# Ternary weights rounded on the scalar engine, weight sums on the vector engine, and one queue for the hidden activations

**Trace summary.** The page is one execution under the profiler, slowest core; times in us unless marked ns, Lnnn a source line. Parts: engine busy times, 40 slices in busy tenths (PEclk is TensorE's granted clock), DMA queues, the critical chain, the costliest instruction groups (busy, mean ns, idle before and its releaser), DMA issues.

```text
span 2122.4 us, 36632 instructions; the slowest of 8 cores (2101.2 to 2122.4 us)
## 1 busy us (share of the span) xinstructions
PE 1900.3 (90%) x11650; PEld 1134.3 (53%) x11650; DVE 1444.6 (68%) x2031; ACT 715.7 (34%) x1590; POOL 678.4 (32%) x1087
## 2 busy tenths in 40 slices
PE   3798999999999999889976979999889989998988
PEld 2675677777777766666663334443334433433433
DVE  4427455657888878877864757777666766777664
ACT  3213556643333322222213413333333322333330
POOL 2002111224444456667561332222212222222211
PEclk9999999999999999999998989999999999999999
DMA  9943666644335433343347864343344444333333
GB/s 193 166 85 108 159 170 192 198 132 123 107 114 145 125 124 111 108 130 112 93 129 156 180 145 88 65 80 62 74 86 90 90 88 87 81 52 66 80 76 80
DMA packets 412351, 241.25 MB, mean 114 GB/s; under 512 B 351104, under 2 KB 356224, under 8 KB 410752
## 3 DMA queue, kind: packets, MB, share of 16 engines
q1 hardware_dynamic: 238592, 118.54, 22.4%
q0 software_dynamic: 19968, 70.01, 13.6%
q10 hardware_dynamic: 153600, 50.36, 12.1%
HBM read 169.35 MB, written 61.87 MB: 109 GB/s over the span
## 4 chain that ended last, share of the span: by engine, by line
PE 34%; DVE 18%; ACTq 12%; issue 12%; POOL 9%; DMA 8%; ACT 5%; SPq 2%; DVEq 1%; POOLq 0%
PE psG L981 12%; ACTq L362 12%; PE psG L1116 7%; PE psO L1144 5%; PE psO L992 4%; PE psBU L1116 3%; DVE H L1489 2%; DMA w<-w13T 2%; DMA TQ<-f1T 2%; ACT H L903 2%; DVE H L1302 2%; POOL TO L578 1%; DVE PRE L1463 1%; DVE XO L1522 1%; SPq L440 1%
## 5 line engine op out<-in xcount | busy, mean ns | idle before, releaser
L981 PE MATMUL psG<-ZT,w 128*128 128x256 bf16 x5376 | 630.3, 279 | 65.2 <-DVE GV L1246 52.0
L981 PEld LDWEIGHTS psG<-ZT,w 128*128 128x128 bf16 x5376 | 533.0, 100 | 156.0 <-issue 75.1
L1116 PE MATMUL psG<-f1q,XA 128*128 128x512 fp8e4 x1536 | 364.9, 395 | 68.9 <-DVE PRE L1463 53.2
L903 ACT ACTIVATE H<-PRE 128x512 f16<-128x512 f32 x256 | 158.2, 618 | 544.0 <-issue 483.5
L1116 PEld LDWEIGHTS psG<-f1q,XA 128*128 128x128 f16 x1536 | 152.9, 100 | 266.0 <-issue 98.4
L992 PE MATMUL psO<-w2sb,GV 128*128 128x512 bf16 x1256 | 276.1, 379 | 0.0
L1472 DVE TENSOR_REDUCE MX<-H 128x1 f32<-128x512 f16 x256 | 174.8, 683 | 144.5 <-ACT H L903 140.5
L787 ACT ACTIVATE GS<-psG 128x256 bf16<-128x256 f32 x352 | 132.5, 380 | 413.4 <-PE psG L981 405.5
L1246 DVE TENSOR_TENSOR GV<-GS,psG 128x256 bf16<-128x256 bf16 x336 | 138.9, 415 | 173.5 <-ACT GS L787 169.7
L1144 PE MATMUL psO<-f2q,AB 128*128 128x512 fp8e4 x1024 | 232.6, 381 | 11.6 <-DVE XO L1522 9.2
L683 POOL TENSOR_SCALAR R<-MR 128x1 f32<-128x1 f32 x32 | 18.6, 582 | 657.0 <-DVE MR L1481 656.9
(11 more groups left out here) (118 smaller groups left out, 2028.8 us busy)
## 6 DMA issues: line engine op xcount, KB each, us to landing
X<-x SPq DMA_DIRECT2D x32, 512.0 KB, 4.5
xoh<-X SPq DMA_DIRECT2D x32, 512.0 KB, 4.5
TQ<-f1T ACTq DMA_DIRECT2D x64, 256.0 KB, 4.4
TQ<-f2T ACTq DMA_DIRECT2D x64, 256.0 KB, 3.7
TQ<-f1T POOLq DMA_DIRECT2D x64, 256.0 KB, 3.7
TQ<-f2T POOLq DMA_DIRECT2D x64, 256.0 KB, 3.5
AB<-H SPq DMA_DIRECT2D x256, 64.0 KB, 2.3
AB<-H ACTq DMA_DIRECT2D x256, 64.0 KB, 4.4
```

The costliest lines, as they stand in the source:

```text
L903: e.activation(out=H[i % 2][:, g * 512:(g + 1) * 512], in_=PRE[n % 4][:], func=AF.Gelu).then_inc(a_h, 1)
L981: mm = e.matmul(psG[n % 3][0:fsz, k * TT:(k + 1) * TT], w13[:, at:at + fsz], ZT[:, c, :], start=(c == 0), stop=(c == NC - 1))
L1116: mm = e.matmul(PS6[n % 4][:], xa(i, ch), f1q[:, g, ch, :], start=(ch == 0), stop=(ch == NC - 1))
```

**Starting point.**

- time, median of 3 runs: 2118.26 us (2116.06 to 2251.9)
- the profiled execution's own time: 2123.91 us
- its span, slowest core: 2122.4 us (2101.2 to 2122.4 over the cores)
- TensorE (PE) busy: 1900.3 us, 90%
- VectorE (DVE) busy: 1444.6 us, 68%
- ScalarE (ACT) busy: 715.7 us, 34%
- GpSimd (POOL) busy: 678.4 us, 32%
- granted TensorE clock by core: 0.96 to 0.975 of full speed

**Computes.**

```python
def act_quant(x):
    scale = 127.0 / jnp.clip(jnp.max(jnp.abs(x), axis=-1, keepdims=True), 1e-05)
    q = jnp.clip(jnp.round(x * scale), -128.0, 127.0) / scale
    return x + jax.lax.stop_gradient(q - x)

def weight_quant(w):
    scale = 1.0 / jnp.clip(jnp.mean(jnp.abs(w)), 1e-05)
    q = jnp.clip(jnp.round(w * scale), -1.0, 1.0) / scale
    return w + jax.lax.stop_gradient(q - w)

def bitlinear(x, w, b):
    xq = act_quant(rmsnorm(x))
    wq = weight_quant(w)
    return jnp.einsum('bsd,fd->bsf', xq, wq) + b

x = x + _L0_attn_ref(_layernorm(x, axis=-1), ...)   # state space, then SwiGLU
y = _layernorm(x, axis=-1)
h = jax.nn.gelu(bitlinear(y, w1, b1), approximate=False)   # w1: 4096 x 1024
x = x + bitlinear(h, w2, b2)                               # w2: 1024 x 4096
```

**Change tried.** ScalarE takes part in making the weights ternary: VectorE clips a piece to plus or minus the scale in one instruction, and ScalarE, one slice later, multiplies by the reciprocal scale and adds a large constant, and then takes the constant off again into fp8. VectorE forms the four weight sums that GpSimd formed; GpSimd is left with the loads and stores of pieces. The pieces have other places among the slices of a tile. SyncE issues the moves of H for both blocks of a pair, ScalarE none; VectorE rounds the second block's H after product A12 and not after S2. In the last tile of the first layer SyncE issues the bias and the first group of f1q ahead of the stores of the quantized x, and groups 1 to 4 ahead of the loads of x. The rearrangement of x for the last three tiles moves into the first three pairs of the second layer.

```diff
--- before.py
+++ after.py
...
+        def load_b1():
+            q.wait_ge(p_val, NG * (NT - 1) + 5)
+            e.dma_start(out=B1T[:], in_=brow(b1d, F2)).then_inc(d_b1, 16)
+
+        def load_f1(g, fs):
+            q.wait_ge(p_val, NG * (NT - 1) + fs)
+            for i in range(4):
+                q.wait_ge(d_ts[i], F1_STORED[i])
+            part = f1h[g].rearrange("a r t -> (a r) t")
+            for k in range(4):
+                e.dma_start(out=f1q[32 * k:32 * (k + 1), g].rearrange("p (c e) t -> p c (e t)", e=2),
+                            in_=part[256 * k:256 * (k + 1)].rearrange(
...
+            if t == NT - 1:
+                load_b1()
+                load_f1(0, 5)
             for b in range(2):
                 store_xq(t - 1, b)
-            if t > 1:
-                for b in range(2):
-                    turn_xq(t - 2, b)
             if t == NT - 1:
-
+                for g in range(1, 5):
+                    load_f1(g, 9)
                 q.wait_ge(v_z, 2 * NT)
                 for i in range(3):
                     load_xa(i)
-                q.wait_ge(p_val, NG * t + 5)
-                e.dma_start(out=B1T[:], in_=brow(b1d, F2)).then_inc(d_b1, 16)
-                for g in range(8):
-                    q.wait_ge(p_val, NG * t + (5 if g == 0 else 9 if g < 5 else 13))
-                    for i in range(4):
-                        q.wait_ge(d_ts[i], F1_STORED[i])
-                    part = f1h[g].rearrange("a r t -> (a r) t")
-                    for k in range(4):
-                        e.dma_start(out=f1q[32 * k:32 * (k + 1), g].rearrange(
-                                        "p (c e) t -> p c (e t)", e=2),
-                                    in_=part[256 * k:256 * (k + 1)].rearrange(
-                                        "(c w e) t -> w c (e t)", c=4, e=2)).then_inc(d_f1[g], 16)
+                for g in range(5, 8):
+                    load_f1(g, 13)
+            elif t > 1:
+                for b in range(2):
+                    turn_xq(t - 2, b)
...
+        def load_ab(i):
+            p, b = divmod(i, 2)
+            q.wait_ge(v_hs, i + 1)
+            if p >= 2:
+                q.wait_ge(p_dn, 7 * (p - 1))
+            dst = AB[p % 2][b][:].rearrange("p h c t e -> p (h c) (t e)")
+            src = H[b][:].rearrange("p (k c n) -> p k c n", k=4, n=64)
+            for a in range(4):
+                for k in range(4):
+                    e.dma_start(out=dst[32 * k:32 * (k + 1), :, 64 * a:64 * (a + 1)],
+                                in_=src[32 * a:32 * (a + 1), k]).then_inc(d_ab[p % 2][b], 16)
...
-        q.wait_ge(v_tn, NPC)
+        q.wait_ge(a_tb, NPC)
         e.dma_start(out=B2T[:], in_=brow(b2d, D)).then_inc(d_b2, 16)
-        load_ab(e, q, 0)
+        load_ab(0)
         load_xa(3)
         for b in range(2):
             store_xo(NT - 1, b)
-        for b in range(2):
-            turn_xq(NT - 2, b)
+        load_ab(1)
         for b in range(2):
             store_xq(NT - 1, b)
         for b in range(2):
             q.wait_ge(d_xo[2 + b], 16 * (NT // 2))
         for b in range(2):
-            turn_xq(NT - 1, b)
+            q.wait_ge(d_xq[b], 16 * NT)
         for i in range(2):
             load_xo(i)
...
-                load_ab(e, q, i)
+                load_ab(i)
+                load_ab(i + 1)
+            if p <= 3:
+                for b in range(2):
+                    turn_xq(NT - 4 + p, b)
...
         def store_b(i):
+            q.wait_ge(a_tb, i + 1)
             e.dma_start(out=weight_part(i), in_=RB[i % 4]).then_inc(d_ts[i % 4], 16)
 
-        def sum_2(quad, W, a, b):
-            if quad or W in (T3, T4):
-                q.wait_ge(g_tt, SUM_AT(quad, W))
+        def store_t(quad, W):
+            q.wait_ge(v_tt, SUM_AT(quad, W) + 1)
             n = RB_OF[W]
-            if W == T1:
-                q.wait_ge(d_ts[4], 16 * quad)
-            if W in (T2, T4):
-                q.wait_ge(d_ts[5], 16 * (2 * quad + (W == T4)))
-            if W == T2:
-                q.wait_ge(g_tt, SUM_AT(quad, T1) + 1)
-            e.tensor_tensor(out=RB[n], in0=RB[a], in1=RB[b], op=ALU.subtract,
-                            saturate=False).then_inc(g_tt, 1)
-            q.wait_ge(g_tt, SUM_AT(quad, W) + 1)
             e.dma_start(out=sum_part(quad, W), in_=RB[n]).then_inc(d_ts[n], 16)
 
         def step_2(i):
-            q.wait_ge(v_tn, i + 1)
-            if i + NTQ < NPC:
-                load_2(i + NTQ)
+            if NTQ <= i + 2 < NPC:
+                load_2(i + 2)
+            if i:
+                store(i - 1)
+
+        def store(i):
             if i < NF1P:
                 store_b(i)
                 return
             quad, n = divmod(i - NF1P, 4)
             if n != 1:
                 store_b(i)
-            if n == 1:
-                sum_2(quad, T1, 1, 0)
-            elif n == 2:
-                sum_2(quad, T2, 2, 4)
-                sum_2(quad, T3, 2, 1)
-            elif n == 3:
-                sum_2(quad, T4, 3, 5)
+            for W in ((), (T1,), (T2, T3), (T4,))[n]:
+                store_t(quad, W)
...
+        def convert(t, n):
+            for _ in range(n):
+                if t in P2 and done[0] < P2[t].stop:
+                    i = done[0]
+                    w, j = TQ[i % NTQ], i % 4
+                    wi = PIECES[i][0]
+                    q.wait_ge(v_cl, i + 1)
+                    q.wait_ge(g_set, 5)
+                    e.activation(out=w[:], in_=w[:], func=AF.Identity, bias=MAGICS[:, 0:1],
+                                 scale=INV[:, wi:wi + 1]).then_inc(a_tm, 1)
+                    q.wait_ge(a_tm, i + 1)
+                    if i >= 4:
+                        q.wait_ge(d_ts[j], 16 * (i // 4))
+                    if i >= NF1P + 4:
+                        q.wait_ge(v_tt, SUM_AT(quad_of(i) - 1, (T1, T3, T3, T4)[j]) + 1)
+                    e.activation(out=RB[j], in_=w[:], func=AF.Identity, bias=MAGICS[:, 1:2],
+                                 scale=1.0, saturate=False).then_inc(a_tb, 1)
+                    done[0] += 1
...
+                if fs - 1 in TERN[t]:
+                    convert(t, 1)
...
             abs_pieces(t, 6)
+            convert(t, 2)
             for b in range(2):
                 copy_z(t + 1, b)
             abs_pieces(t, 6)
+            convert(t, 3)
             centre(t, 0)
...
-            if i % 2:
-                load_ab(e, q, i)
...
         def step(i):
+            if i:
+                sums_2(i - 1)
             wi = PIECES[i][0]
             w = TQ[i % NTQ]
-            j = i % 4
             q.wait_ge(v_th, 5)
             q.wait_ge(d_tw[i % NTQ], 16 * (i // NTQ + 1))
-            if i:
-                q.wait_ge(v_tn, i)
-            e.tensor_scalar(out=TM[:], in0=w[:], scalar1=TH[:, 0, wi:wi + 1], scalar2=None,
-                            op0=ALU.is_gt, saturate=False).then_inc(v_tm, 1)
-            q.wait_ge(v_tm, i + 1)
-            if i >= 4:
-                q.wait_ge(d_ts[j], 16 * (i // 4))
-            if i >= NF1P + 4:
-                q.wait_ge(g_tt, SUM_AT(quad_of(i) - 1, (T1, T3, T3, T4)[j]) + 1)
-            e.scalar_tensor_tensor(out=RB[j], in0=w[:], scalar=TH[:, 1, wi:wi + 1], in1=TM[:],
-                                   op0=ALU.is_lt, op1=ALU.subtract, reverse1=True,
-                                   saturate=False).then_inc(v_tn, 1)
+            e.tensor_scalar(out=w[:], in0=w[:], scalar1=SW[:, wi:wi + 1], scalar2=NEGSW[:, wi:wi + 1],
+                            op0=ALU.min, op1=ALU.max).then_inc(v_cl, 1)
+
+        def sums_2(i):
+            if i < NF1P:
+                return
+            quad, n = divmod(i - NF1P, 4)
+            if n:
+                q.wait_ge(a_tb, i + 1)
+            for W, a, b in ((), ((T1, 1, 0),), ((T2, 2, 4), (T3, 2, 1)), ((T4, 3, 5),))[n]:
+                if quad or W in (T3, T4):
+                    q.wait_ge(v_tt, SUM_AT(quad, W))
+                if W == T1:
+                    q.wait_ge(d_ts[4], 16 * quad)
+                if W in (T2, T4):
+                    q.wait_ge(d_ts[5], 16 * (2 * quad + (W == T4)))
+                if W == T2:
+                    q.wait_ge(v_tt, SUM_AT(quad, T1) + 1)
+                e.tensor_tensor(out=RB[RB_OF[W]], in0=RB[a], in1=RB[b], op=ALU.subtract,
+                                saturate=False).then_inc(v_tt, 1)
...
+                    e.reciprocal(out=INV, in_=SW[:]).then_inc(v_th, 1)
+                    e.tensor_scalar(out=NEGSW[:], in0=SW[:], scalar1=-1.0, scalar2=None,
                                     op0=ALU.mult).then_inc(v_th, 1)
...
-            tern(t, 3)
+            tern(t, 2)
             add_out(t, 0)
             stats_out(t, 0)
-            tern(t, 4)
+            tern(t, 3)
...
-                if i < NB and P in (A11, S2):
-                    quant_h(i + (P == S2))
+                if i < NB and P in (A11, A12):
+                    quant_h(i + (P == A12))
...
```

(41 more changed lines are left out.)

**Predicted.** TensorE, busy 90% of the span, was taken to bound the kernel; 2118 less 80 (second layer), 20 (first layer) and 15 (between) gave about 2003 us, raised to 2015 for new SyncE waits, range 1980 to 2060.

**Outcome.** The edit saved 4.8% of the run time.

The changed kernel takes 2014.71 us (median; 2012.74 to 2028.35), where the kernel before takes 2118.26 us: 104 us less. The ratio is 0.9523, with a 95% interval of 0.9469 to 0.9577.

A forecast was written before the change was run, and what follows sets the result against it.

The forecast's parts named there:

- The main cause: Second layer: ScalarE's 18.9 us of issuing the second H's move delays its next gelu, so TensorE stops; 80 us.
- the term for the second layer: Second layer: most of TensorE's stall and slow clock goes, 6 us for each of about 14 pairs, 80 us.
- the one for the first layer: First layer, tiles 9 to 14: VectorE, 81% busy, is relieved of the ternary select and TensorE idles less; 20 us.
- 12 us held back for new waits on SyncE: Whole kernel: allowance for new waits on SyncE, raising the summed 2003 us to the forecast 2015 us.
- the gelu 14 us earlier: Second layer: next block's gelu waits only for the first move, ended near 1485, so starts some 14 us earlier.
- the stop and the slow matmuls behind it: Second layer: TensorE stands still 5.9 us, then takes 3.57 us for eight matmuls; most of this should go.
- The strongest rival: Second layer: SyncE's 32 issues cost 38 us, period grows to 62 us, kernel 2150 us; slower by over 2%: 0.03.
- 15 us to the earlier loads of f1q and the rearrangement of x moved out of the way: Between the layers: TensorE is idle 20 us in the 100 from 1100; these two reorderings should give 15 us.

**Why the prediction was right, and which step of it was wrong.**

The prediction was 2015 us with a range from 1980 to 2060, and 2014.71 us were measured. It named the main cause rightly. That the middle of the range was met so closely is luck in part: the term for the second layer was too small (80 us, measured 89.6), the one for the first layer was wrong outright (20 us gained, measured 3.7 us lost), and 12 us held back for new waits on SyncE covered the difference.

**The main cause: the gelu no longer waits behind ScalarE's own DMAs.** The prediction put 80 us on ScalarE's issuing of the second block's 16 moves ahead of its next gelu, behind which TensorE ran out of PSUM buffers, stopped and then ran slowly. From block 4 on (counted from 0; 14 pairs) the second layer went from 859.2 to 769.6 us (median of the cores): 89.6 us, of the 106 us that the median core gained. With the second block's moves put back on ScalarE the kernel took 2104.89 us, and that stretch 860.7 us. With both moves on SyncE, and the second H rounded one product later, as the only changes to the kernel before, it took 2041.61 us, and the stretch was 769.6 us. With both moves left on SyncE, but the gelu made to wait for both, the kernel took 2086.09 us. So it is the moment at which the gelu may start that counts: in the pairs looked at, 3.25 us after the block's first matmul in the changed kernel, 10.2 us with the added wait, 14.2 us before. VectorE alternates between emptying PSUM and taking the maximum of H, so once the gelu is late it stands in the maximum (10.49 us before, 6.57 us with the added wait) and TensorE follows. The prediction expected the gelu 14 us earlier; it came 11 us earlier (14.2 less 3.25), since the gelu then waits for PRE, its own input, which is not there before the block's first matmuls are done.

**The size of that term.** The prediction gave 6 us for each of 14 pairs; 89.6 over 14 pairs is 6.4 us. Both things that it named, the stop and the slow matmuls behind it, show again when the moves go back. With the moves back on ScalarE eight matmuls behind a stop of 4.44 us took 3.57 us and not 1.73 us; that is TensorE at about the lower of its two levels, 1.2 of 2.4 GHz. From 1500 to 1700 us the granted clock was 0.95 before and 1.00 after.

**One queue for both moves.** The strongest rival was that SyncE's 32 issues would cost what ScalarE's did, 38 us a pair, and with the other transfers fill the pair. They took 21.96 us; and even 38 us and the 10 us of the other transfers would have stayed under the 52.3 us that a pair now takes. What ScalarE's queue took, 18.86 us for 16, was no price that SyncE had to pay. Why ScalarE's took so long stays open. In the kernel before, ScalarE's first three issues, beside SyncE's own moves, took 0.61 to 0.64 us each, as SyncE's did (0.62 us); its longest (2.96, 1.52 and 2.47 us) came from 1494.56 us on, when SyncE had issued its last load (1492.29 us and 0.94 us long). The Trainium skill ("DMA: Bandwidth & Descriptors", section "Issuing engines are not separate DMA queues") says that several issuing engines feed the same DMA engines, and that issuing from more than one saves only the sequencer's time. The figures here agree: from the first issue to the last the 32 moves took 27.2 us over two queues and 21.96 us over one.

**The first layer: the step that failed.** The prediction counted 20 us there, from VectorE's freed time. The eight tiles from tile 7 on took 544.6 us before and 548.3 after, 3.7 us more. With VectorE's two comparisons and GpSimd's sums put back, and all else as changed, the kernel took 2009.92 us against 2014.71, and its median core some 5 us less than the changed kernel's. The gain was turned into a new wait. On the slowest core the kernel before shows TensorE waiting 25.9 us for VectorE's gate product from 830 to 1045 us, and after only 5.8 us; but it then waits 21.0 us for ScalarE's norm of the next tile. One such wait, in the timeline of the changed kernel:

```profile
862.22 0.69 DVE L1356 TENSOR_TENSOR TO<-TQ,TO 128x512 fp8e4<-128x512 fp8e4 x1
863.00 0.69 DVE L1356 TENSOR_TENSOR TQ<-TQ 128x512 fp8e4<-128x512 fp8e4 x1
...
866.57 0.54 POOL L585 DMA_DIRECT2D f2h<-TO  x1
...
870.80 0.69 DVE L1356 TENSOR_TENSOR TO<-TQ,TO 128x512 fp8e4<-128x512 fp8e4 x1 [6.31 <-DMA f2h<-TO]
871.40 0.54 DVE L1338 TENSOR_SCALAR TQ<-TQ,SW,SM 128x512 f32<-128x512 f32 x1
...
872.04 0.81 ACT L829 ACTIVATE TQ<-TQ,SM 128x512 f32<-128x512 f32 x1 [5.78 <-DVE TQ L1338]
873.06 0.72 ACT L836 ACTIVATE TQ<-TQ,SM 128x512 fp8e4<-128x512 f32 x1 [0.20 <-ACT TQ L829]
873.68 1.22 ACT L767 ACTIVATE R<-X,SM 128x1024 bf16<-128x1024 f32 x1
...
875.16 1.01 PE L1028 MATMUL psO<-IDB,R 128*128 128x128 bf16 x8 [8.63 <-ACT R L767]
```

It reads from the top: VectorE forms a sum at 862.22, and GpSimd, busy with other work, issues its store only at 866.57. VectorE's next sum into the same buffer needs that store done, and waits 6.31 us. The clip stands behind it, ScalarE's rounding behind the clip, the norm of the next tile behind the rounding, and TensorE waits 8.63 us for the norm. Before, GpSimd formed the sums and issued their stores itself; its sums waited for no store, and the clips, the roundings and the norm did not stand behind them. With the sums alone put back on GpSimd the wait for the norm fell to 5.5 us, GpSimd waited 5.4 us for such stores, and the three tiles 12 to 14 fell from 222.6 to 211.5 us, though the time of the slowest core did not show it (2014.1 us). In the kernel before these three tiles took 224.4 us. So clip and rounding, with the pieces' new places, gained 12.9 us there, and the sums on VectorE took 11.1 of them back.

The five tiles before them, in which the first sum comes only at 767.4 us, near their end, lost 5.5 us, and 6 us came back with VectorE's two comparisons and GpSimd's sums put back. The sums are not the cause there: with them on GpSimd the five tiles took 326.1 us, against 325.7. There the kernel before had little to give (TensorE busy 291 of 300 us from 500 to 800 us), and from 500 to 800 us after it waits 10.0 us for the same norm. That ScalarE's roundings ahead of the norm cause this was not tried by itself.

**Between the layers.** The prediction gave 15 us to the earlier loads of f1q and the rearrangement of x moved out of the way; the stretch fell from 205.1 to 188.2 us, 16.9. It is two effects: SyncE's two moves of H alone made the stretch 8.8 us longer (213.9 us, against 205.1), and with them in place the new order of SyncE's work took 27 us off (186.7 us, both with comparisons and sums as before). The traces of those two kernels show where: TensorE waited 14.0 us for the loads of f1q with the old order and not at all with the new one, and for VectorE's update of XO 12.7 and 3.7 us. The first goes with the earlier loads of f1q; which part brings the second was not tried.

**What to carry to other kernels.**

An engine that issues DMAs is as blocked as one that computes, and the profile's busy time doesn't show it: look for "issue" as what ended the idle time of an engine with a compute instruction next, and for its queue on the chain of waits (here 18.86 us of issuing ahead of a gelu cost 6.4 us in each of 14 pairs). Before work is moved to a freer engine, look at which waits come along with it, above all waits for a store to free a buffer, and at what stands behind them in the new engine's order; free time in the sum says nothing on that. When a change has parts, time each stretch between two marks on the median core: in three tiles of the first layer one part of this change gained 12.9 us and another lost 11.1, and no end-to-end time would have shown it.

**What the runs showed of the hardware that was not expected.**

One queue was no slower for both H than two: 16 issues of 64 KB took 10.53 us on SyncE and, 2.2 us of that overlapping, 16 more took 18.86 us on ScalarE; 32 in a row took 21.96 or 21.45 us on SyncE, with its stores and loads behind them. One such move landed 2.3 us after its issue from SyncE and 4.4 us after its issue from ScalarE (medians, kernel before). Why issuing took longer on ScalarE was not shown: what its queue takes with no other transfer in flight was not measured. A 128x512 fp8 subtraction took 1107 ns on GpSimd and 689 ns on VectorE, yet the slower engine was the better place for it, as the three tiles 12 to 14 show (211.5 against 222.6 us).
